# Batches written out, constant products on TensorE, and exponentials ahead of a copy

## What was changed

`Fori` over the batches becomes a Python loop for all engines, so that every batch is written out and every semaphore value is a constant; SyncE's loop too. On TensorE `warm` issues products of constants into a bank of `pair3` whose last job has been copied out, at the places and in the numbers of four tables: 10 in the middle and 68 at the end of periods in a batch with a front behind it, 30 and 63 in the last batch. ScalarE does the exponential of the one-head attention before the copies of slots F and G of its period, and not after them.

```diff
+WARM_MID = {30: 2, 34: 2, 42: 2, 44: 2, 46: 2}
+WARM_END = {0: 8, 4: 4, 8: 5, 12: 4, 16: 5, 20: 5, 24: 5, 28: 5, 32: 7, 36: 9, 40: 4, 42: 1, 44: 6}
+ALONE_MID = {16: 2, 18: 2, 20: 2, 22: 2, 24: 2, 26: 2, 28: 2, 30: 2, 32: 2, 34: 2, 36: 2, 38: 2, 40: 2, 42: 2, 44: 2}
+ALONE_END = {16: 9, 20: 9, 24: 9, 28: 9, 32: 9, 36: 9, 40: 9}
...
-            with eng.Fori(0, B - 1) as b:
+            for b in range(B - 1):
                 for j in range(FIRST, LAST_PERIOD, 2):
                     eng_period(b, j, front=b + 1 + (j + AHEAD) // TPB)
...
-                if not isinstance(b, int):
+                if b < B - 1:
                     store_parts(b + 1)
...
-            with sp.Fori(0, B - 1) as b:
+            for b in range(B):
                 batch(b)
-            batch(B - 1)
...
+                if slot == "F" and not in_first_front(fb, name):
+                    last_f.append(number)
+
+            last_f = []
+
+            def warm(b, j, with_front, alone):
+
+                if not begun(b) or not last_f or j >= TPB and b == B - 1:
+                    return
+                count = (alone if b == B - 1 and j >= FIRST else with_front).get(j % TPB, 0)
+                if count:
+                    copied(pe, last_f[-1])
+                for _ in range(count):
+                    mm(pair[3][:, 0, 0:P], wo_cols[:], W_cols[:, 0, :])
...
                 if before is not None:
+                    warm(b, j, WARM_MID, ALONE_MID)
                     pe.wait_ge(s_pen, m + 2)
...
                     products(g, number)
+                warm(b, j, WARM_END, ALONE_END)
                 job(b, j + 1, "F", front)
...
+                if front is not None:
+                    attention_exp(place(j), front)
                 for slot in "FG":
                     copy_out(b, j, slot, front)
                 if front is not None:
-                    front_ops(place(j), front)
+                    normalise(place(j), front)
+                    conv_step(place(j), front)
```

More of the change, by code:

```diff
@@ L891, in penalty, with normalise @@
                                      bias=top_b[:, s, 7:8], scale=-1.0).then_inc(s_pen, 1)
-            def front_ops(p, fb):
+            def normalise(p, fb):
                 if p == HB_AT:
@@ L897, in front_ops, with attention_exp @@
                                          scale=bn_scale[:]).then_inc(s_hb, 1)
+            def attention_exp(p, fb):
                 if p in EXP_AT:
@@ L905, in front_ops, with conv_step @@
                                          accum_out=row_sum[:]).then_inc(s_prob, 1)
+            def conv_step(p, fb):
                 if p == CONV_AT:
```

## The computation

```python
# x is (8, 750, 128); h becomes (8, 746, 128)
h = batchnorm(relu(conv5(x, W) + b))              # a context of 5 frames, statistics over batch and time
h = h + attention(layernorm(h), Wq, bq, Wk, bk)   # one head over 746 tokens, values = its input
y = layernorm(h)
y = y + depthwise_conv3(y) + pos_b
q, k, v = split(y @ qkv_w.T + qkv_b)              # 8 heads of 16
logits = (q * scale) @ k.T                        # 746 x 746 for each head
keep the 16 largest of each row, softmax over them, times v
h = h + out @ wo_w.T + wo_b
```

## Where the time went without the edit

| | |
|---|---|
| time, median of 3 | 1470.95 us (1463.3 to 1471.75) |
| profiled execution | 1473.6 us, span 1471.9 us |
| busy | TensorE 1105.9 us (75%), VectorE 1157.4 (79%), ScalarE 994.5 (68%), GpSimd 245.1 (17%) |
| mean granted clock of TensorE | 0.875 |
| chain that ended last, whole span | PE 38%, DVE 18%, ACT 16%, issue 12% |
| one scan of VectorE: `top_a`, `rest`, `top_b` | 0.936, 0.925, 0.925 us |
| one penalty, one `wT` on ScalarE | 0.881, 0.810 us |
| one looped batch: the same stretch of TensorE's products starts at 511.50 and, four batches on, at 1160.13 us | 162.2 us |
| instruction fetch, two queues | 1.87 and 0.75 MB |

### Its profile

One profiled execution on the slowest core, in us unless ns is written; L12 is line 12 of the kernel. 1 busy time (PEld: TensorE's weight loads), 2 busy tenths in 40 slices (PEclk: granted clock), 3 DMA queues, 4 the chain that ended last, 5 costly groups with the idle time before them and its releaser, 6 DMA issues.

```text
span 1471.9 us, 36705 instructions
## 1 busy us (share of the span) xinstructions
PE 1105.9 (75%) x12301; PEld 836.3 (57%) x12301; DVE 1157.4 (79%) x2007; ACT 994.5 (68%) x1675; POOL 245.1 (17%) x623
## 2 busy tenths in 40 slices
PE   6955577777787877777877877777877787787765
PEld 4633356655665666555655656655655565555544
DVE  1123689898889978998988988898989889898773
ACT  1144477777767867777767877777777877776554
POOL 0003100221013210221112110311122201321001
PEclk9988699789978989899979998899989989998767
DMA  2100000010001000101001010101001000100000
GB/s 76 31 0 20 32 15 18 23 45 26 14 18 50 18 27 13 39 28 30 18 14 45 18 30 18 42 18 30 18 23 45 22 17 18 50 18 27 14 13 12
DMA packets 36805, 37.93 MB, mean 26 GB/s; under 512 B 5048, under 2 KB 36472, under 8 KB 36600
## 3 DMA queue, kind: packets, MB, share of 16 engines
q1 hardware_dynamic: 36600, 35.31, 7.8%
HBM read 22.80 MB, written 12.49 MB: 24 GB/s over the span
## 4 chain that ended last, share of the span: by engine, by line
PE 38%; DVE 18%; ACT 16%; issue 12%; POOL 1%; ACTq 1%; DVEq 0%; POOLq 0%
PE pair L588 37%; ACT pen L890 8%; DVE rest L1028 7%; DVE top_a L1023 7%; DVE top_b L1034 3%; ACT wT L881 3%; ACT prob L904 2%; ACT stack L933 1%; PE pair L634 1%; POOL o_n L570 1%; ACT qf L857 0%; ACT yT L851 0%; DVE ln_stats L975 0%; ACT y2a L909 0%; ACTq L887 0%
## 5 line engine op out<-in xcount | busy, mean ns | idle before, releaser
L588 PE MATMUL pair<-stack 98*128 98x128 bf16 (+1 forms) x3072 | 535.0, 271 | 271.1 <-ACT pen L890 181.8
L588 PEld LDWEIGHTS pair<-stack 98*128 98x128 bf16 (+1 forms) x3072 | 300.5, 107 | 397.4 <-ACT pen L890 221.8
L881 ACT ACTIVATE wT<-pair 128x768 f32<-128x768 f32 x384 | 311.1, 810 | 262.0 <-PE pair L588 261.2
L1023 DVE MAX8 top_a<-pair 128x8 f32<-128x746 f32 x384 | 346.6, 936 | 174.1 <-PE pair L588 95.4
L588 PE MATMUL pair<-neg_big,pen 128*128 128x128 bf16 x2304 | 396.2, 240 | 0.0
L1028 DVE MATCH_REPLACE8 rest<-top_a,pair 128x746 f32<-128x746 f32 x384 | 352.2, 925 | 0.0
L1034 DVE MAX8 top_b<-rest 128x8 f32<-128x746 f32 x384 | 339.1, 925 | 0.0
L890 ACT ACTIVATE pen<-pair,top_b 128x746 bf16<-128x746 f32 x384 | 322.7, 881 | 10.1 <-DVE top_b L1034 1.2
L588 PEld LDWEIGHTS pair<-neg_big,pen 128*128 128x128 bf16 x2304 | 250.3, 109 | 41.6 <-issue 19.5
L561 POOL CAST shift<-top_a 128x2 bf16<-128x2 f32 x192 | 37.3, 194 | 972.7 <-DVE top_a L1023 917.2
L588 PE MATMUL pair<-wT,v_aug 128*32 128x128 f32 x4608 | 172.9, 307 | 6.6 <-ACT qf L857 5.7
(11 more groups left out here) (114 smaller groups left out, 1037.9 us busy)
## 6 DMA issues: line engine op xcount, KB each, us to landing
qk_parts<-parts SPq DMA_DIRECT2D x48, 192.0 KB, 1.9
stack<-qk_parts SPq DMA_DIRECT2D x128, 72.0 KB
stack<-qk_parts SPq DMA_DIRECT2D x128, 48.0 KB
stack<-qk_parts SPq DMA_DIRECT2D x128, 24.0 KB
x_sb<-in_x_dram SPq DMA_DIRECT2D x8, 375.0 KB
out_dram<-res SPq DMA_DIRECT2D x8, 320.0 KB
out_dram<-res SPq DMA_DIRECT2D x8, 53.0 KB
W_rows<-in_L_tok_W_dram SPq DMA_DIRECT2D x1, 320.0 KB, 2.9
```

What stands on the lines that cost most here:

```text
L588: return nc.tensor.matmul(o, lhsT=l, rhs=r, start=start, stop=stop, skip_group_check=True)
L881: nc.scalar.activation(wT[:, (i // GROUP) % 2, :, i % GROUP, :].rearrange("p (f k) q -> p f k q", f=2), pair[2][:, :, 0:3 * P].rearrange(" ...
L1023: apart(nc.vector.max(top_a[:, s, :], pair[s][:, :, 0:H2])).then_inc(s_ta, 1)
```

## A guess before measuring

VectorE was taken to set the pace, about 144 us a batch, with 17.7 us of waits. From 1471 us, 62 us for seven batches and 8 us for the last were taken off: 1401 us, range 1362 to 1440.

## Measured

Run time went down by 5.8%.

The changed kernel takes 1384.26 us (1383.09 to 1385.42) against 1469.31 us of the kernel before: a ratio of 0.9419, with a 95% interval of 0.9386 to 0.9453, so 5.8% faster. The span of the profiled execution is 1382.3 us, and the mean granted clock of TensorE rose from 0.875 to 0.977.

The account below looks back on a forecast made before the run.

Parts of the forecast that it names:

- Half of 17.7 us a batch: Looped batches: of 162.2 us each, 17.7 us are VectorE's waits; half was counted as gained, 62 us over seven.
- The first term: Looped batches: engines working out the loop's wait values cause waits; issue time 14.2% against 3.8%, 17 us a batch.
- The second term, the clock: TensorE's clock, 0.85 in a looped stretch and 0.70 in the last batch, should lift; 8 us added for the last batch.
- The two overlap: Looped batches: gains from loop and clock overlap, so only half of 17.7 us a batch was counted, 62 us.
- The exponentials were counted as nothing: Exponentials ahead of the `att` copy shift TensorE's transposes by one 0.37 us copy; ScalarE's work stays the same; no gain counted.
- The floor: Middle of the kernel: VectorE sets the pace at 6.02 us a period, 144.5 us a batch over twenty-four periods.
- The products fit into the waits: TensorE: 78 added products, 20 us a batch, mostly stand ahead of work waiting for an exponential or penalty.
- The feared way: Products miss the waits and land in TensorE's chain stretches, 140 us over seven batches, about 1541 us; slower by over 1%: 0.06.

## Review

### Why the prediction was right, and where it wasn't

The main cause of the gain is TensorE's clock. The constant products added to the kernel before, with the loop and the order of the exponentials left alone, took it from 1470.4 to 1411.9 us, which is 58.5 of the 85 us, and raised the mean granted clock from 0.875 to 0.968. In the stretch from 1062 to 1118 us the clock was 0.85 before and with the batches merely written out, and 1.00 with the products. That it is the clock, and not merely TensorE being at work, shows in the changed kernel with half of the products: TensorE waits 165.7 instead of 104.3 us for penalties, yet the four looped batches in which the clock hardly fell take 151.1 to 151.4 us, as with all of them (151.1), and the three with a stretch of 56 us at 0.91 or 0.92 take 152.5 to 152.6 us. Of the clock's direction the Trainium skill says, in "TensorE: Matmul & The Clock Gate", Part 1: "the default state is throttled, and activity releases the throttle." This case's traces agree: in the kernel before, matmuls of 128 columns start each 0.11 us right after a gap of 3.45 us, and each 0.06 us some 4 us later.

**The total and its direction held.** 1401 us was forecast with a range of 1362 to 1440, and 1384.26 us came. That it came so near is partly luck. Half of 17.7 us a batch for the loop and the clock together was a choice that no row gives, and it was met, 8.8 us against 8.7 us measured; within it the shares were wrong, and what was missed elsewhere all lay on the same side.

**The first term was given to the wrong part.** The prediction read 14.2% issue time in the loop's chain of waits against 3.8% in the batch that was written out already, called the difference 17 us a batch, and named the loop's computed wait values as the first of two causes. That step failed. The batch that it was compared with is the last, which has no next batch's front to prepare, so its work was another. With the batches written out alone the kernel took 1456.0 us, 14.5 us less, or 1.4 us in each looped batch by the trace, and on top of the products it gave 2.4 us a batch (155.3 to 152.9). What writing out removes is one gap on TensorE at the end of each pass, 3.3 us on average (20.0 us over six). With the products in both, the period that holds it fell from 9.58 to 7.16 us, and the next, in which the clock was down for a time, from 7.63 to 6.11 us. It gives part of that back: in short periods where nothing else is late, 6.00 us in the loop are 6.11 us written out.

**The second term, the clock, was right in kind and was undersized.** The prediction took half of 17.7 us a batch for both causes together, 62 us over seven batches, and 8 us for the last batch, where the clock alone was to change. Without the exponentials, both causes gave 8.7 us a batch (161.6 to 152.9 us), 61 us over seven; of these the constant products alone gave 6.3 us a batch (to 155.3 us). The last batch gained 12.0 us instead of 8 (110.4 to 98.4 us), nearly all of it from the clock: it takes 98.8 us with the products alone, and 109.4 us with the writing out alone. Some 4 us more came before the first of these batches, where the prediction had nothing: the first scan of its period 14 starts at 204.3 us before and at 200.1 us in the changed kernel.

**"The two overlap" was wrong.** Products alone give 58.5 us, writing out alone 14.5 us, and both together 72.6 us (1397.8 us): they add up, as far as the executions of the kernel before, which lie between 1462 and 1473 us, let one say. In a looped batch they gave 1.4 and 6.3 us alone and 8.7 us together. The products shorten the matmuls, but they leave the gap at the loop's end, in which none runs, and the stretch at the lower clock near it; only the writing out removes these.

**The exponentials were counted as nothing, and gave 13.6 us.** The argument was that ScalarE does the same work in another order, and that TensorE's transposes move by one copy. The kernel with the exponential behind the copy took 1397.8 us against 1384.3 us. ScalarE had been idle for 0.58 us ahead of the `att` copy, waiting for TensorE, while the exponential behind it was ready. The order put that idle time in front of the penalty in five periods of a batch, by 0.26 to 0.47 us each, and a batch fell from 152.9 to 151.1 us. The step that failed was to look at the moved operation's own readers, and not at what stands behind it in the queue.

**The floor held.** The prediction set 144 us a batch as the least, from a cycle of 6.02 us. The changed kernel is at 151.1 us: most periods at 6.09 to 6.18 us, the rest, from 6.35 to 7.11 us, in seven periods with more front or end work.

**The products fit into the waits, as forecast, and barely.** 78 products a batch were priced at 0.26 us each; doubling them measured 0.22 us for each one more. With the products alone, ten of the looped kernel's 24 periods took 5.98 to 6.02 us, five of them with products in them, which is what the shortest period took before (6.00 us). The feared way, products that land on the chain of waits, is real a step further on: twice as many took 1440.9 us, with 6.5 of the added 17.5 us a batch coming through.

### What to carry to other kernels

Read the granted clock of a stretch before its waits: where TensorE works in bursts and waits for another engine's result in between, a few products of constants in the wait can be worth more than writing out the loop (here 58.5 us against 14.5 us), and how many is found by trying both fewer and more (here half of them took 6 us more, twice as many 57 us more). A share of "issue" on a chain of waits isn't what a loop costs; compare the lengths of equal periods, and look at the one that holds the loop's end and the one behind it. On an engine that takes its operations in the program's order, as ScalarE does in these timelines, look at what stands behind an operation that waits: a ready one may go ahead of it, and what comes later in the queue, here the penalty, is then not late.

### What the runs showed of the hardware

- The gap at a loop's end was 3.1 to 3.7 us on TensorE and hardly changed with the products (20.0 us over six passes without them, 21.1 us with them). What it is made of no run here shows.
- Waits on constants were not cheaper than waits on computed values. In the loop, whether with the products or without, VectorE's first `top_a` starts about 0.09 us after the scores that it waits for have ended; in every batch that is written out, the last batch of the kernel before too, it starts 0.20 us after. That is the 0.11 us by which the short periods are longer when written out. In the rows below the scores start at 677.26 us and `top_a` at 677.96, 0.70 us later, in the changed kernel; with the products in the loop they start at 694.08 and 694.67 us, 0.59 us apart:

```profile
677.26 0.55 PE L592 MATMUL pair<-stack 96*128 96x373 bf16 x3 [0.34 <-ACT pen L910]
677.96 1.78 DVE L1049 MAX8 top_a<-pair 128x8 f32<-128x746 f32 x2 [0.31 <-PE pair L592]
```

```profile
694.08 0.55 PE L593 MATMUL pair<-stack 96*128 96x373 bf16 x3 [0.73 <-ACT pen L914]
694.67 1.78 DVE L1052 MAX8 top_a<-pair 128x8 f32<-128x746 f32 x2 [0.59 <-PE pair L593]
```

- In the periods behind which a new head begins (j = 16, 22, 28 and so on) TensorE is later too when written out: its scores start about 0.14 us after the end of a penalty, in the loop about 0.06 us, which is what it is in all other periods. A penalty takes 0.88 us, and the rows below have it start at 682.43 and 699.14 us. Where nothing else is late these periods take 6.18 us, the others 6.11. Why either is so stays open. The changed kernel, and the products in the loop:

```profile
682.43 1.72 ACT L910 ACTIVATE pen<-pair,top_b 128x746 bf16<-128x746 f32 x2
...
683.45 0.54 PE L592 MATMUL pair<-stack 96*128 96x373 bf16 x3 [0.95 <-ACT pen L910]
```

```profile
699.14 1.72 ACT L914 ACTIVATE pen<-pair,top_b 128x746 bf16<-128x746 f32 x2
...
700.08 0.55 PE L593 MATMUL pair<-stack 96*128 96x373 bf16 x3 [0.79 <-ACT pen L914]
```

- The clock's response isn't in proportion to the work added: 355 of the 660 products could go (two records each, 1320 to 610 records), and the mean clock fell from 0.977 to 0.957 only.
- On the changed kernel the chain of waits names only 14% of the span, so its shares can't be set beside those of before; the lengths of periods and the windows can.
